# Score products on 32-row tiles, and expert outputs with w2 stationary and weighted hidden layers

## The chip, the cores and the metric

One Trainium2 chip, 8 cores, each with 2 of the 16 sequences and nothing exchanged between cores. The time is the device time of the slowest core in microseconds (us). Engines: PE is TensorE, PEld its weight loads, DVE VectorE, ACT ScalarE, POOL GpSimd, SP SyncE, whose queue issues most DMAs.

## What is computed

A transformer layer without masks: attention on a normalised x with low-rank additions to all four projections and a bias that grows with the distance of key and query, then a mixture of 8 experts of which each token takes 2.

```python
Q, K, V = (lora_linear(ln(x), W, b, A, Bm) for q, k, v)       # 16 heads of 8
scores = Q @ K.T / sqrt(8) + slope[h] * (pos_k - pos_q)        # 512 x 512 for each head
attn = softmax(scores)
x = x + ln(x) + rezero * lora_linear(attn @ V, Wo, bo, Ao, Bo)
n = ln(x)
gates, idx = top_k(softmax(n @ gate_w + gate_b), 2)
h = relu(n @ w1[e] + b1[e])                                    # 8 experts, 256 hidden
x = x + sum_e weight[token, e] * (h @ w2[e] + b2[e])
```

## The kernel before

A core takes its two sequences ("batches", b = 0, 1) one after the other. In attention the 16 heads come in G = 4 groups of J = 4, and a step is one group with one of QT = 4 blocks of 128 positions, so there are STEPS = 32 steps. Scores are computed twice. `score` makes them with queries on the partitions so that VectorE can take a maximum along each row (`take_max`, two heads, 1024 columns at once, L845). `score_t` makes them transposed, with the negated maximum already added by the product, so that ScalarE takes the exponential (`exp_tile`, L737) and the result is at once the operand of the context product (`weigh`, L552).

The maximum, the bias of distance and both parts of a split of Q and K ride in the rows of a stack of 128 rows: three parts of 32 rows (8 of each of the four heads) and then 32 rows of constants, in which each head has 8. As all four heads share the stack, each head's K is a copy `own` in which the rows of the others are multiplied with 0 (`head_mask`). These copies are built by VectorE and ScalarE for the first groups (L978, L715) and by GpSimd (L377) for the rest. Q and K are projected whole, split, and put into the stacks by DMAs of SyncE (`place_group`, L321, six for each group). The maxima of a group are transposed (`max{k}`), written in two parts (L729, L849) and placed in the stack by two DMAs of the same queue (L332).

The loop runs over SLOTS = 39 slots. In slot t TensorE issues step t's four scores and, LAG = 6 slots later, its four transposed scores, and step w - 1's four context products in one go. Each context product is 128 rows by 32 columns of the array. Scores use PSUM banks 0 to 3, transposed scores two banks in turn (four once scores are done), small passes (transposes, projections, gate logits) the single bank 7. TensorE runs all of it in the order of the program. The small passes of batch 0 stand in slots 25 to 35 (`small_in_slot`).

For the experts `hidden` makes 2 chunks of 128 hidden rows by 512 tokens, three products each (L578 to L580). ScalarE adds b1 and takes the relu (L800). `expert_out` has h as the stationary operand, 16 records of 128 columns an expert (L652), into three banks in turn, and VectorE multiplies each expert's output with its token weights and adds it (`add_expert`, L923, four times 128 columns). b2 comes as weights times b2 in a pass of its own. The first two experts' hidden layers stand in slots 36 and 37, with their relu on VectorE (L880). The token weights come from a chain of small VectorE operations (`gate_weights`, L898 to L910).

Of the kernel before, what the change touches and what calls it, by code (L numbers as in the profile page):

```python
# [27 lines left out]
P = 128  # L28
# [26 lines left out]
CONST_AT = PARTS * PART_ROWS  # L55
MAX_ROW = CONST_AT + 2
K_RING = 4

LAG = QT + 2
SLOTS = STEPS + LAG + 1  # L60
A_BANKS = 4
B_BANK, B_RING = 4, 2
CTX_BANK, SMALL_BANK = 6, 7
LATE_B = J * (STEPS - LAG)
# [3 lines left out]
ACT_OWN = 2  # L68
PROBS_RING = 2
# [5 lines left out]
EARLY_IN_SLOT = {36: 0, 37: 1}  # L75
EARLY = FC * len(EARLY_IN_SLOT)
Y_BANK, Y_RING = 4, 3
# [12 lines left out]
SMALL_AFTER_HIDDEN = {2: "ctx1_0", 7: "gate1"}  # L90
SMALL_AFTER_OUT = {2: "ctx1_1", 3: "attn1", 4: "out1", 5: "wT0", 6: "x2_1", 7: "b2_0", 10: "wT1", 12: "b2_1"}
SMALL = [n for t in range(-1, SLOTS) for n in small_in_slot(t)] + \
        [d[n] for n in range(EXPERTS) for d in (SMALL_AFTER_HIDDEN, SMALL_AFTER_OUT) if n in d]
# [7 lines left out]
WHOLE_IN_SLOT = {0: 1, 2: 2, 3: 3}  # L101

# [17 lines left out]
def layer(nc, d, out):  # L120
    with ExitStack() as ctx:
# [7 lines left out]
        small = PS[:, SMALL_BANK, :]  # L129
# [15 lines left out]
        head_mask = sb("head_mask", [P, J])  # L145
# [15 lines left out]
        own = sb("own", [P, K_RING, J, S], F32R)  # L161
# [18 lines left out]
        b1 = sb("b1", [P, E * FC])  # L180
        b2 = sb("b2", [E, C])
        wT = [sb(f"wT{b}", [E, S]) for b in range(B)]
# [13 lines left out]
        early_h = w1[:, :, :].rearrange("p e f -> p (e f)")  # L196
        h = lambda m: early_h[:, m * S:(m + 1) * S] if m < EARLY else probs[:, (m - EARLY) % H_RING // J, (m - EARLY) % J, :]
# [26 lines left out]
        mask_in, own_built_act, own_built = sem("mask_in"), sem("own_built_act"), sem("own_built")  # L224
# [10 lines left out]
        hidden_ready, early_h_ready, h_ready = sem("hidden_ready"), sem("early_h_ready"), sem("h_ready")  # L235
        y_ready, y_added = sem("y_ready"), sem("y_added")
        stored = sem("stored")

# [3 lines left out]
        def whole_bank(m):  # L242
            return PS[:, (CTX_BANK, B_BANK, B_BANK + 1, CTX_BANK)[m], :]

        def own_k(k, j):

            return own[:, k % K_RING, j, :]

        def group_built(eng, k):


            if k == 0:
                eng.wait_ge(built_dve, 4)
            else:

                if k <= ACT_OWN:
                    eng.wait_ge(own_built_act, 2 + J * k)
                else:
                    eng.wait_ge(own_built, J * (k - ACT_OWN))
# [6 lines left out]
        def chunk_bias(m):  # L266
            return b1[:, m % (E * FC):m % (E * FC) + 1]

        def h_made(eng, m):

            if m < EARLY:
                eng.wait_ge(early_h_ready, m + 1)
            else:
                eng.wait_ge(h_ready, m - EARLY + 1)

        def hidden_bank(m):
            return PS[:, B_BANK + m % B_RING if m < EARLY else m % H_BANKS, :]

        def st_bank(n):

            return PS[:, B_BANK + n % B_RING if n < LATE_B else n % A_BANKS, :]
# [5 lines left out]
        def _(sp):  # L287
# [11 lines left out]
            sp.dma_start(b1[:, :], d["b1T"]).then_inc(b_in, 16)  # L299
            sp.dma_start(b2[:, :], d["b2"]).then_inc(b_in, 16)  # L300
# [4 lines left out]
            for b in range(B):  # L305
                from_g = 1 if b == 0 else 0
                for i, stack in enumerate((Qst[b], Kst[b])):
                    sp.dma_start(stack[CONST_AT:, from_g:, :].bitcast(F32),
# [3 lines left out]
            def place_group(k):  # L312
# [3 lines left out]
                for i, (stack, parts) in enumerate(((Kst[b], (whole_hi, whole_lo, whole_hi)), (Qst[b], (whole_hi, whole_hi, whole_lo)))):  # L316
# [3 lines left out]
                    for n, part in enumerate(parts):  # L320
                        sp.dma_start(stack[PART_ROWS * n:PART_ROWS * (n + 1), g, :].bitcast(F32), part[heads, m, :].bitcast(F32))\  # L321
                          .then_inc((k_placed, q_placed)[i][k], 16)

            for k in range(1, ACT_OWN + 1):
# [780 lines left out]
```

## Time and profile before

| | |
|---|---|
| median of 3 runs | 203.43 us (203.07 to 203.68) |
| profiled execution, span of the slowest core | 201.7 us |
| spans of the eight cores | 197.2 to 201.7 us |
| TensorE, VectorE, ScalarE, GpSimd busy | 92%, 65%, 57%, 27% |

The span is the time from the first to the last instruction of a core. Of the profiled execution the page gives no time beside it; the median of the runs, which also holds what lies around the span, is 1.7 us above it. Positions in the trace are us from the span's start. A record's duration is from its start to its modelled end, so neighbouring records of one engine overlap, and distances between starts tell more than durations.

### The profile page before, as it was taken

The page shows a single profiled execution, that of the slowest core. Times are in us where ns is not written, and L with a number is a line of the kernel's source. Part 1 is how long each engine was busy: PE and PEld are TensorE (multiplying, and loading weights), DVE is VectorE, ACT ScalarE, POOL GpSimd, SP SyncE. Part 2 cuts the span into 40 slices and gives each one's busy share as a digit, 9 for nine tenths or more (in the row PEclk, how much of TensorE's full clock was granted, in tenths as well). Part 3 has the DMA queues.
Part 4 walks back from the last instruction along what each step waited for, and adds up shares of the span by engine and source line. Part 5 has one row for each costly group of instructions (what it writes and reads, how often), then busy time and mean ns, then how long its engine had stood idle before and what let it go on. Part 6 is the DMA issues. An engine that isn't in the chain of part 4 may idle for free.

```text
span 201.5 us, 2849 instructions; the slowest of 8 cores (197.2 to 201.7 us)
## 1 busy us (share of the span) xinstructions
PE 184.8 (92%) x1012; PEld 116.9 (58%) x1012; DVE 131.8 (65%) x301; ACT 115.1 (57%) x204; POOL 54.3 (27%) x41
## 2 busy tenths in 40 slices
PE   0389998699999999999999999899999999999992
PEld 0362655344544445454555453345799998988991
DVE  0963489978787687877778875733855869243343
ACT  3141758677667686676856668885344443453320
POOL 8000164283899998438000000000000000000000
PEclk9999999999999999999999999999999999999998
DMA  4879514231203002000000000000000000100001
GB/s 122 189 209 268 123 39 106 52 98 46 61 0 79 2 20 65 0 7 0 3 0 0 8 0 2 3 3 0 2 0 3 0 0 3 52 0 0 5 0 52
DMA packets 8224, 8.18 MB, mean 41 GB/s; under 512 B 1865, under 2 KB 6161, under 8 KB 8082
## 3 DMA queue, kind: packets, MB, share of 16 engines
q1 hardware_dynamic: 7696, 7.40, 14.2%
q10 hardware_dynamic: 514, 0.60, 1.1%
q8 instruction: 8, 0.13, 0.3%
q14 instruction: 6, 0.05, 0.1%
HBM read 3.67 MB, written 0.52 MB: 21 GB/s over the span
## 4 chain that ended last, share of the span: by engine, by line
PE 82%; DVE 7%; DMA 4%; ACT 2%; issue 2%; SPq 1%; DVEq 0%
PE PS L536 16%; PE PS L652 14%; PE PS L552 14%; PE PS L520 13%; PE PS L578 4%; PE PS L580 4%; PE PS L579 4%; DVE rowmax L845 4%; PE PS L433 3%; DMA LB<-in_BT 3%; PE PS L509 2%; PE PS L492 2%; PE PS L428 2%; PE PS L590 1%; ACT probs L737 1%
## 5 line engine op out<-in xcount | busy, mean ns | idle before, releaser
L845 DVE TENSOR_REDUCE rowmax<-PS 128x2 f32<-128x1024 f32 x64 | 76.0, 1219 | 20.2 <-PE PS L520 20.2
L737 ACT ACTIVATE probs<-PS 128x512 f32<-128x512 f32 x128 | 70.9, 596 | 28.9 <-PE PS L536 27.0
L536 PE MATMUL PS<-Qst,own 128*128 128x512 f32 x128 | 50.2, 435 | 1.4 <-ACT probs L737 0.7
L520 PE MATMUL PS<-own,Qst 128*128 128x512 f32 x128 | 44.0, 425 | 1.5 <-DVE rowmax L845 1.3
L536 PEld LDWEIGHTS PS<-Qst,own 128*128 128x128 f32 x128 | 22.0, 188 | 36.0 <-ACT probs L737 31.6
L377 POOL TENSOR_SCALAR own<-Kst,head_mask 128x512 fp32r<-128x512 f32 x20 | 31.0, 1567 | 15.9 <-PE PS L536 11.6
L552 PE MATMUL PS<-probs,V 128*32 128x512 f32 x256 | 34.1, 605 | 0.0
L800 ACT ACTIVATE probs<-PS,b 128x512 f32<-128x512 f32 x28 | 19.2, 688 | 21.3 <-PE PS L580 20.7
L520 PEld LDWEIGHTS PS<-own,Qst 128*128 128x128 f32 x128 | 24.2, 194 | 11.5 <-DVE rowmax L845 4.2
L923 DVE SCALAR_TENSOR_TENSOR x_in<-PS,weight,x_in 128x128 f32<-128x128 f32 x56 | 15.9, 346 | 20.1 <-PE PS L652 19.9
L652 PEld LDWEIGHTS PS<-w,probs 128*128 128x128 f32 x224 | 26.8, 192 | 1.0
L652 PE MATMUL PS<-w,probs 128*128 128x128 f32 x224 | 27.0, 275 | 0.0
L578 PE MATMUL PS<-whole_hi,w_hi 128*128 128x512 f32 x32 | 13.8, 433 | 0.0
L580 PE MATMUL PS<-whole_hi,w_lo 128*128 128x512 f32 x32 | 12.7, 397 | 0.0
L579 PE MATMUL PS<-whole_lo,w_hi 128*128 128x512 f32 x32 | 12.6, 395 | 0.0
L398 POOL TENSOR_TENSOR whole_lo<-full,whole_hi 128x512 fp32r<-128x512 f32 x4 | 5.1, 1274 | 24.2 <-ACT whole_hi L704 24.2
L552 PEld LDWEIGHTS PS<-probs,V 128*32 128x32 f32 x256 | 5.0, 108 | 9.6 <-issue 8.2
L585 PE MATMUL PS<-LB,LA 8*128 8x128 f32 x8 | 2.1, 436 | 8.3 <-DMA LB<-in_BT 8.3
L578 PEld LDWEIGHTS PS<-whole_hi,w_hi 128*128 128x128 f32 x32 | 6.0, 189 | 1.8 <-issue 0.8
L580 PEld LDWEIGHTS PS<-whole_hi,w_lo 128*128 128x128 f32 x32 | 6.0, 188 | 1.4
L585 PEld LDWEIGHTS PS<-LB,LA 8*128 8x128 f32 x8 | 1.8, 323 | 8.3 <-DMA LB<-in_BT 8.3
L579 PEld LDWEIGHTS PS<-whole_lo,w_hi 128*128 128x128 f32 x32 | 6.1, 191 | 0.8
(97 smaller groups left out, 152.5 us busy)
## 6 DMA issues: line engine op xcount, KB each, us to landing
w<-in_w SPq DMA_DIRECT2D x1, 1024.0 KB, 11.1
Kst<-whole_hi SPq DMA_DIRECT2D x14, 64.0 KB, 2.0
Qst<-whole_hi SPq DMA_DIRECT2D x14, 64.0 KB, 2.0
x_in<-in_x SPq DMA_DIRECT2D x2, 256.0 KB, 4.0
full<-in_consts ACTq DMA_DIRECT2D x1, 512.0 KB, 7.9
out<-x_in SPq DMA_DIRECT2D x2, 256.0 KB, 2.3
Kst<-whole_lo SPq DMA_DIRECT2D x7, 64.0 KB, 2.0
Qst<-whole_lo SPq DMA_DIRECT2D x7, 64.0 KB, 2.0
```

Of the source, the lines that this page charges most:

```text
L377: pool.tensor_scalar(own_k(k, j), Kst[b][:, g, :].bitcast(F32), head_mask[:, j:j + 1], None, ALU.mult)\
L520: pe.matmul(PS[:, j, :], Qst[b][:, g, q * P:(q + 1) * P], own_k(t // QT, j), start=True, stop=True)\
L536: pe.matmul(st_bank(n), own_k(w // QT, i)[:, q * P:(q + 1) * P], Qst[b][:, g, :], start=True, stop=True).then_inc(st_ready, 1)
L552: last = pe.matmul(ctx_bank[32 * j:32 * j + 32, :], values[:, at:at + 32], probs[:, w % PROBS_RING, j, :], start=first, stop=last_one)
L578: pe.matmul(bank, w1_hi[:, e, cols], x_hi[b], start=True, stop=False)
L579: pe.matmul(bank, w1_hi[:, e, cols], x_lo[b], start=False, stop=False)
L580: pe.matmul(bank, w1_lo[:, e, cols], x_hi[b], start=False, stop=True).then_inc(hidden_ready, 1)
L652: last = pe.matmul(bank[:, q * C:(q + 1) * C], h(FC * n + c)[:, q * P:(q + 1) * P], w2[:, FC * e + c, :], start=c == 0, stop=c == FC - 1)
L737: act.activation(probs[:, w % PROBS_RING, i, :], st_bank(n), ACT.Exp)\
L800: act.activation(h(m), hidden_bank(m), ACT.Relu, bias=chunk_bias(m)).then_inc(h_ready, 1)
L845: dve.reduce_max(rowmax[k % 2][:, 2 * p:2 * p + 2, q], PS[:, 2 * p:2 * p + 2, :], AX_X).then_inc(max_taken, 1)
L923: last = dve.scalar_tensor_tensor(out=acc[b][:, q, :], in0=PS[:, Y_BANK + n % Y_RING, q * C:(q + 1) * C], scalar=weight[b][:, q, e:e + 1], ...
```

## The change

**Scores.** The rows of the stack are permuted: head j has rows 32j to 32j + 31, its eight positions of each part next to one another with the constant as fourth. A score product then takes 32 rows of the array, and the masked copies `own` are gone with all that built them. The partitions that a placement writes lie 4 apart. In a slot TensorE now goes through two sides: two transposed scores (heads 2 and 3 at side 0, 0 and 1 at side 1), two scores of the other heads, and half a context product (256 of the 512 queries), which is 1.5 slots behind. The transposed scores and the small passes from slot 6 share three PSUM banks (4, 5, 7) in turn, `probs` has three steps instead of two, and there is one slot more (40). SyncE places groups 1, 2 and 3 before it waits for the first maxima.

**Experts.** VectorE makes max(h, -b1) times the token weight (`weighted_hidden`), where the weights of an expert, one row of wT, are spread over 128 partitions by a DMA (`spread`). The part b1 times w2 that this leaves out is added to b2 once (`b2p`, 16 products in slot 31). `expert_out` has w2 stationary and h moving (512 columns), adds up over all eight experts in one bank for each batch, and is turned back at the end (`y0`, `y1`) after a copy by ScalarE. No hidden layer stands in the slots any more, and wT0 stands in slot 38.

```diff
+KINDS = PARTS + 1
+HEAD_ROWS = KINDS * D
+def stack_row(j, kind, d):
+    return HEAD_ROWS * j + KINDS * d + kind
 LAG = QT + 2
-SLOTS = STEPS + LAG + 1
+SLOTS = STEPS + LAG + 2
+RING_BANKS = (4, 5, SMALL_BANK)
+B_HEADS = (2, 3, 0, 1)
-PROBS_RING = 2
+PROBS_RING = 3
...
-             29: ["out0"], 34: ["x2_0"], 35: ["gate0"]}.get(t, [])
+             29: ["out0"], 31: ["b2p"], 34: ["x2_0"], 35: ["gate0"], 38: ["wT0"]}.get(t, [])
...
-SMALL_AFTER_HIDDEN = {2: "ctx1_0", 7: "gate1"}
-SMALL_AFTER_OUT = {2: "ctx1_1", 3: "attn1", 4: "out1", 5: "wT0", 6: "x2_1", 7: "b2_0", 10: "wT1", 12: "b2_1"}
+SMALL_AFTER_HIDDEN = {0: "ctx1_0", 1: "ctx1_1", 2: "attn1", 3: "out1", 5: "x2_1", 6: "gate1", 7: "wT1"}
+SMALL_AFTER_OUT = {E + Y_LAG - 1: "y0", EXPERTS + Y_LAG - 1: "y1"}
...
-            for k in range(1, ACT_OWN + 1):
+            for k in range(1, G):
                 place_group(k)
...
-                if k == 0:
-                    for later in range(ACT_OWN + 1, G):
-                        place_group(later)
                 if k + G < GROUPS:
                     place_group(k + G)
             for b in range(B):
-                sp.wait_ge(y_added, E * (b + 1))
+                sp.wait_ge(small_emptied, small_before(f"wT{b}") + 1)
+                for e in range(E):
+                    if b:
+                        sp.wait_ge(h_ready, FC * (E * (b - 1) + e + 1))
+                    sp.dma_start(token_weights(b, e), wT[b][e:e + 1, :].unsqueeze(1).to_broadcast([1, P, S])).then_inc(spread_in[b][e], 16)
...
+            def ring_free(tile):
+                n = RING_TILES.index(tile)
+                if n < len(RING_BANKS):
+                    pe.wait_ge(hi_ready, WHOLE)
+                    pe.wait_ge(small_emptied, small_before("max0") + 1)
+                    return
+                held = RING_TILES[n - len(RING_BANKS)]
+                if held in SMALL:
+                    pe.wait_ge(small_emptied, small_before(held) + 1)
+                else:
+                    pe.wait_ge(probs_ready, held + 1)
...
+                elif name == "b2p":
+                    for m in range(E * FC):
+                        last = pe.matmul(small[0:E, 0:C], b1_apart[:, m, :], w2[:, m, :], start=m == 0, stop=m == E * FC - 1)
...
-                pe.matmul(PS[:, j, :], Qst[b][:, g, q * P:(q + 1) * P], own_k(t // QT, j), start=True, stop=True)\
+                rows = head_rows(j)
+                pe.matmul(PS[:, j, :], Qst[b][rows, g, q * P:(q + 1) * P], Kst[b][rows, g, :], start=True, stop=True)\
...
+                rows = head_rows(B_HEADS[i])
+                ring_free(J * w + i)
+                pe.matmul(st_bank(J * w + i), Kst[b][rows, g, q * P:(q + 1) * P], Qst[b][rows, g, :],
...
+                for side in range(2):
+                    if b_step:
+                        if w % QT == 0 and side == 0:
+                            k = w // QT
+                            pe.wait_ge(negmax_placed[k % 2], 32 * (k // 2 + 1))
+                        score_t(w, 2 * side)
+                        score_t(w, 2 * side + 1)
+                    if t < STEPS:
+                        score(t, 2 * side)
+                        score(t, 2 * side + 1)
+                    unit = 2 * w + side - 3
+                    if 0 <= unit < 2 * STEPS:
+                        weigh(unit // 2, unit % 2)
+                    if side == 0 and names and names[0].startswith("max"):
+                        pass_small(names.pop(0))
...
-                for q in range(QT):
-                    for c in range(FC):
-                        last = pe.matmul(bank[:, q * C:(q + 1) * C], h(FC * n + c)[:, q * P:(q + 1) * P], w2[:, FC * e + c, :],
-                                         start=c == 0, stop=c == FC - 1)
+                for c in range(FC):
+                    last = pe.matmul(bank, w2[:, FC * e + c, :], h(FC * n + c), start=False, stop=e == E - 1 and c == FC - 1)
...
+            def copy_y(b):
+                act.wait_ge(y_ready, E * (b + 1))
+                act.activation(xnT[b][:, :], y_bank(b), ACT.Copy).then_inc(y_copied, 1)
...
+                    dve.scalar_tensor_tensor(out=h(m), in0=hidden_bank(m), scalar=minus_b1[:, m % (E * FC):m % (E * FC) + 1],
+                                             in1=token_weights(b, e), op0=ALU.max, op1=ALU.mult).then_inc(h_ready, 1)
...
+            for n in range(EXPERTS):
+                if n in (0, 1):
+                    scale_ctx(1, n)
+                if n == 4:
+                    add_out(1)
+                    token_scales(X1[1:2])
+                    normalise(X1[1], xn[1], 0)
+                if n == 6:
+                    split_x(1)
+                if n == 7:
+                    gate_logits(1)
+                    gate_weights(1)
+                weighted_hidden(n)
+                if n == E + 1:
+                    finish(0)
+            finish(1)
```

## Rows read from the trace of the kernel before

**Rows 1.** The page: busy time, granted clock by slice, chain by engine.
```profile
PE 185.6 (92%) x1012; PEld 117.2 (58%) x1012; DVE 132.0 (65%) x301; ACT 115.0 (57%) x204; POOL 54.3 (27%) x41
...
PEclk9999999889999999999999999999999999999999
...
PE 79%; DVE 8%; DMA 5%; ACT 3%; issue 2%; ACTq 1%; SPq 0%; DVEq 0%
```

**Rows 2.** Groups by form: shapes and count, busy us, mean ns, idle before.
```profile
L859 DVE TENSOR_TENSOR full<-PS,inv 128x256 f32<-128x256 f32 x4 | 1.7, 424 | 0.1
...
L969 DVE SCALAR_TENSOR_TENSOR Qst<-PS,stack_bias,lo_rows_hi 128x512 fp32r<-128x512 f32 x1 | 0.8, 751 | 1.0 <-ACT lo_rows_hi L696 1.0
```

**Rows 3.** Timeline of one slot: start us, duration us, instructions, idle before.
```profile
75.02 1.06 PE L552 MATMUL PS<-probs,V 128*32 128x512 f32 x8
...
76.02 0.30 PEld L536 LDWEIGHTS PS<-Qst,own 128*128 128x128 f32 x2 [0.84 <-ACT probs L737]
76.02 0.73 PE L536 MATMUL PS<-Qst,own 128*128 128x512 f32 x2
...
76.56 2.27 ACT L737 ACTIVATE probs<-PS 128x512 f32<-128x512 f32 x4 [0.82 <-PE PS L536]
76.59 0.86 PE L520 MATMUL PS<-own,Qst 128*128 128x512 f32 x3
...
77.25 2.36 DVE L845 TENSOR_REDUCE rowmax<-PS 128x2 f32<-128x1024 f32 x2 [0.74 <-PE PS L520]
...
78.12 0.16 PEld L552 LDWEIGHTS PS<-probs,V 128*32 128x32 f32 x8 [0.25 <-issue]
```

**Rows 4.** Timeline around slot 6, where the transposed scores begin.
```profile
35.97 0.64 SPq L332 DMA_DIRECT2D Qst<-nm_lo  x1
...
37.77 0.50 PE L536 MATMUL PS<-Qst,own 128*128 128x512 f32 x1 [0.71 <-DMA Qst<-nm_lo]
...
38.51 1.22 SPq L321 DMA_DIRECT2D Qst<-whole_hi  x2
...
38.98 2.52 DVE L845 TENSOR_REDUCE rowmax<-PS 128x2 f32<-128x1024 f32 x2 [0.45 <-PE PS L520]
```

**Rows 5.** Two us: busy (records) by engine PE, PEld, DVE, ACT, POOL; clock; DMA.
```profile
38.00:40.00 2.00, 2.00 (x6) 1.42 (x6) 1.55 (x2) 0.75 (x2) 0.00 (x0) 0.59 0.48 118
```

**Rows 6.** Timeline from the last reductions to the expert loop, and the last issue.
```profile
119.36 3.55 DVE L845 TENSOR_REDUCE rowmax<-PS 128x2 f32<-128x1024 f32 x3
...
125.17 0.28 DVE L849 SCALAR_TENSOR_TENSOR nm_lo<-PS,nm_hi 16x128 fp32r<-16x128 f32 x1 [2.26 <-ACT nm_hi L729]
...
129.47 1.11 DVE L834 TENSOR_SCALAR xn<-X,nr 128x128 f32<-128x128 f32 x4
...
137.25 1.45 DVE L880 TENSOR_SCALAR w<-PS,b 128x512 f32<-128x512 f32 x2 [2.29 <-PE PS L580]
...
142.14 0.18 DVE L898 TENSOR_REDUCE tiny<-gates 128x4 f32<-128x32 f32 x1
...
142.36 0.50 PE L578 MATMUL PS<-whole_hi,w_hi 128*128 128x512 f32 x1
...
144.59 0.19 DVE L910 SCALAR_TENSOR_TENSOR weight<-rank,gates 128x32 f32<-128x32 f32 x1
...
198.98 0.38 SPq L343 DMA_DIRECT2D out<-x_in  x1
```

**Rows 7.** The chain that ended last, in order of time: start, us, what.
```profile
29.20 0.86 PE PS L509 x2
...
171.59 1.78 PE PS L652 x16
174.77 1.78 PE PS L652 x16
```

**Rows 8.** DMA issues: count, KB each, median us to landing.
```profile
x_in<-in_x SPq DMA_DIRECT2D x2, 256.0 KB, 4.5
...
out<-x_in SPq DMA_DIRECT2D x2, 256.0 KB, 2.3
```

More of the change, by code:

```diff
@@ L101, with ring_tiles, ring_bank @@
 WHOLE_IN_SLOT = {0: 1, 2: 2, 3: 3}
+def ring_tiles():
+    tiles = []
+    for t in range(LAG, SLOTS):
+        b_step = t - LAG < STEPS
+        names = small_in_slot(t)
+        if b_step:
+            tiles += [J * (t - LAG), J * (t - LAG) + 1]
+        if names and names[0].startswith("max"):
+            tiles.append(names.pop(0))
+        if b_step:
+            tiles += [J * (t - LAG) + 2, J * (t - LAG) + 3]
+        tiles += names
+    return tiles
+RING_TILES = ring_tiles()
+def ring_bank(tile):
+    return RING_BANKS[RING_TILES.index(tile) % len(RING_BANKS)]
 def head(g, j):
@@ L429, in turn, with tokens_times @@
                 return last
-            def tokens_times(srcT, w, width):
+            def tokens_times(small, srcT, w, width):
                 for q in range(QT):
@@ L463, in pass_small @@
                     fill(name)
-                    last = turn(attn)
+                    last = turn(small, attn)
                 elif kind.startswith("out"):
@@ L467, in pass_small @@
                     pe.wait_ge(weights_ready, 5)
-                    last = tokens_times(attnT, WT[:, 3, :], P)
+                    last = tokens_times(small, attnT, WT[:, 3, :], P)
                 elif kind == "x2":
@@ L471, in pass_small @@
                     pe.wait_ge(normalised, B + b + 1)
-                    last = turn(xn[b])
+                    last = turn(small, xn[b])
                 elif kind.startswith("wT"):
@@ L477, in pass_small @@
                         last = pe.transpose(small[0:E, q * P:(q + 1) * P], weight[b][:, q, :], ident[:, :])
-                elif kind == "b2":
+                elif name == "b2p":
                     fill(name)
-                    last = tokens_times(wT[b], b2[:, :], P)
+                    pe.wait_ge(b_in, 16 * 3)
+                    pe.wait_ge(w2_in, 16)
+                    for m in range(E * FC):
+                        last = pe.matmul(small[0:E, 0:C], b1_apart[:, m, :], w2[:, m, :], start=m == 0, stop=m == E * FC - 1)
+                elif kind in ("y0", "y1"):
+                    fill(name)
+                    pe.wait_ge(y_copied, b + 1)
+                    for q in range(QT):
+                        last = pe.transpose(small[:, q * P:(q + 1) * P], xnT[b][:, q * P:(q + 1) * P], ident[:, :])
                 else:
@@ L484, in pass_small @@
                     pe.wait_ge(gate_in, 16 * 2)
-                    last = tokens_times(xnT[b], gate_w[:, :], E)
+                    last = tokens_times(small, xnT[b], gate_w[:, :], E)
                 filled(last)
@@ L769, in _ @@
                     exp_tile(w, 1)
+                if t >= 15 and (t - 15) % (2 * QT) == 0:
+                    copy_ctx((t - 15) // (2 * QT))
                 if t % QT == 0 and QT <= t <= STEPS:
@@ L864, in add_out @@
                 dve.wait_ge(x1_ready, b + 1)
-                dve.tensor_tensor(X1[b][:, :, :], small.rearrange("p (q c) -> p q c", q=QT), X1[b][:, :, :], ALU.add)\
+                dve.tensor_tensor(X1[b][:, :, :], small_of(f"out{b}").rearrange("p (q c) -> p q c", q=QT), X1[b][:, :, :], ALU.add)\
                    .then_inc(small_emptied, 1)
@@ L1087 @@
     arrays["b1T"] = ffn("b1").reshape(E * FC, P).T
+    apart = np.zeros((P, E, FC, E), ffn("b1").dtype)
+    for e in range(E):
+        apart[:, e, :, e] = ffn("b1")[e].reshape(FC, P).T
+    arrays["b1_apart"] = apart.reshape(P, E * FC * E)
     arrays["w2"] = ffn("w2")
     arrays["b2"] = ffn("b2")
-    for name in ("ident", "slopes", "consts", "head_mask"):
+    for name in ("ident", "slopes", "consts"):
         arrays[name] = const[name]
```

338 lines of the change are left out of this document (120 added, 218 removed).

## The prediction, made before the change ran

> **What bounds the kernel now.** I read the page's shares first, then the chain that ended last, then one slot of the attention loop in order of time, and last the two ends of that loop. TensorE is busy 92% of the 201.7 us and carries 79% of the chain [rows 1]. A busy TensorE can still be one that waits, so the slot decides [rows 3]. From one context product (75.02) to the next (78.12) is 3.10 us: 1.00 for the four fp32 context products, then eight score products in 2.10. Score products start 0.23 apart where nothing is waited for, so 1.86 of the 2.10 is work. VectorE has two reductions a slot, 1.155 us apart back to back (the pair in 2.36 is one pitch and one full 1.20), ScalarE four exponentials 0.557 apart: 2.31 and 2.23 us. Both wait for TensorE. So in slots 6 to 31 a slot can lose at most 0.79 us before VectorE binds.
> By engine TensorE works, and VectorE stands 35% of the time [rows 1]: what matters is how long TensorE takes from one release of VectorE to the next.
>
> The stretches: VectorE's first reduction of slot 6 begins at 38.98 [rows 4], its last of slot 31 ends at T = 122.91 [rows 6]. That is 83.9 us for 26 slots. From T to the end of the span are 78.8 us; the expert loop starts at 142.36 (T + 19.5) [rows 6] and runs 3.18 us an expert, sixteen records of 0.111 us in each output product [rows 7].
>
> **Part 1, score products on 32-row tiles.** Each half slot now issues two transposed scores, two scores (four different row groups and PSUM banks), then half a context product. Terms for one half slot:
> - The exposed weight load after a change of array shape: 0.11 (two loads in 0.30 at 0.19 each give that pitch; the engine's loads are idle through all of the context product) [rows 3].
> - Four score products. Upper bound, no overlap: 4 x 0.233 = 0.93. Lower bound, full overlap: 0.24. The nearest row is the context product: four column tiles of 512 fp32 columns take 1.00 us, one whole fp32 product of that width 0.86 [rows 3, 7], so tiles run together here, and its eight loads lie in 0.16 us, so loads to different tiles do as well. I take 0.28.
> - The change to column tiles, 0.11 (0.34 from the last score to the context product against 0.233), and the half context product: 0.43 of stream and the same 0.14 over it, 0.57.
> Sum 1.07, below VectorE's 1.155: VectorE binds, and I take 1.18 for in-order hand-overs. The transposed scores need the third last ring bank; two exponentials are 1.11, so ScalarE just keeps up.
>
> Where the row shows four column tiles almost free, the Trainium skill (TensorE: Matmul & The Clock Gate, Part 3) has 3.07 times for four row tiles of 512 columns. By it the four would take 0.30 and the half slot 1.09, which leaves VectorE the bound.
>
> 52 halves x 1.18 = 61.4. Added: six negated maxima on VectorE (0.21 each) and the waits around them, 6 x 0.3 = 1.8. The small passes of batch 0 at slots 25, 26, 27, 29 hold TensorE 0.6, 0.6, 0.55 and 1.05 and wait twice some 0.75 for the scaling (0.42 plus a reciprocal [rows 2]): 4.2. The maxima's placement: filled 1.3 us into a slot, rest written at 2.6, second DMA issued at 3.3 and landed 1.8 later [rows 4], so 5.1 against two slots of 2.4 and a boundary: some 0.15 of stall, seven times, 1.0. Sum 68.4.
>
> **The SyncE queue.** Before, placement of groups 1 and 2, then the maxima of group 0 (second issue 35.97, the first transposed score released at 37.77), then group 3 [rows 4]. Now group 3 stands ahead: six issues x 0.6 = 3.7 us [rows 4]. TensorE's four first scores overlap and bring the parts some 0.8 us earlier, so the queue is free at 36.6 and the maxima land at 36.6 + 0.7 + 1.8 = 39.1, not 37.77. Slot 6's scores stand behind that product: VectorE's first reduction of slot 6 moves to 39.9. The idle stretch before it already drops the granted clock to 0.59 from 38 to 40 in this core [rows 5], that is, it spends most of it at 1.2 GHz; after a longer one I charge 1.5 us (half clock adds 0.9 a half slot for two halves, less overlap). If no core drops, nothing.
> T after = 39.9 + 68.4 + 1.5 = 109.8, 13.1 earlier.
> The masked copies of K vanish from GpSimd, ScalarE and VectorE. They are built while Q's first rows are not yet there, or slots ahead of their use, and on GpSimd (27% busy [rows 1]) nobody waits for them: nothing.
>
> **Part 2, from T to the end.** An fp32 product of 128 columns is 0.222 (16 records in 1.78 [rows 7]), of 512 columns 0.86.
> - b2p, in slot 31, is 16 products of 128 columns: 3.55 us on TensorE, from T - 1.0 to T + 2.55; the exponentials behind it starve.
> - Slot 32, with max7 behind b2p: half a slot of TensorE (1.3), the transpose 0.3, and ScalarE's and VectorE's parts of the maximum with hand-overs (0.75) have the rest written at T + 4.9; the norm behind it on VectorE is 5.4 (125.17 to 130.58 [rows 6]): T + 10.0. TensorE reaches it through slots 32 to 34 (2.4 each) at T + 10.3: no stall. Slot 35 with the gate logits to T + 15, slots 36 and 37 to T + 19.7, last exponential T + 20.
> - Early hidden layers at slots 36, 37 are gone: 2 x 1.4 return later.
> - wT0 in slot 38 now waits for the token weights: the exponential with its hand-overs, 0.3, and 2.65 us of small operations (142.14 to 144.78 [rows 6]), the wait's hand-over 0.1, give T + 23.1, so TensorE stands 2.3 us. Before, nobody on TensorE waited for them. Transposes, last half product: hidden(0) starts at T + 24.3.
> - Queue behind: wT0 copied T + 24.25, spread DMA. Not in the trace; bounds from 2.3 (a store of the same 256 KB at a quiet time) to 4.5 (a load of 256 KB in the crowd of the start [rows 8]); I take 2.7: T + 27, when VectorE reaches it after the scaling. Weighting a chunk is 0.75 [rows 2] and two together 1.45, as the early hidden chunks on VectorE [rows 6], half of TensorE's 3.13: hidden, except where the norm (4.8) or gate (3.6) of batch 1 stands before it.
> - Expert by expert: attn1 ends T + 30.1; b2 product 0.87; out(0) T + 32.7; out(1) T + 36.9 with out1; norm of batch 1 done T + 41.1, TensorE at its transposes T + 41.45, no stall; gate1 T + 46.2; hidden(7) T + 49.35; wT1 waits for token weights until T + 50.25, 0.9 of stall; out(7) T + 58.8; copy of y0 0.85 waited, transposes, T + 60.3; then eight experts x 3.15 and 0.87 less the two hidden layers done: out(15) T + 83.5.
> - Tail: copy 0.85, transposes 0.6, addition 0.8, and 2.7 from there to the end (as before, 198.98 [rows 6] to 201.7): T + 88.5.
> An expert itself gains only 16 records x 0.111 against 4 x 0.431: 0.05 us. So this stretch grows from 78.8 to 88.5, by 9.7 us: 3.6 b2p less what ScalarE catches up, 2.3, 0.9 and 0.85 waits, 2.8 hidden layers without cover, 1.5 more tail, the rest spare passes. I add 0.7 for a clock that may fall in the wait at T + 21.
> Span: 109.8 + 88.5 + 0.7 = 199.0. The profiled span of 201.7 stands 1.7 under the median 203.43; with it 200.7 us.
>
> **Rivals.**
> - PE-bound half slots (slower side). TensorE's loads of 128 columns keep their 0.11 pitch although they go to four row groups: 0.33 more, half slot 1.35 less 0.04 of overlap. For it: the two loads in 0.30 [rows 3]. Against: the loads of column tiles. It decides from 1.24 a half slot (where 52 x 0.06 eats the gain); at 1.35 the end is 200.7 + 52 x 0.17 = 209.5. A mid value of 1.25 gives 204.3.
>   The Trainium skill (TensorE: Matmul & The Clock Gate, LDWEIGHTS) has a load cost its columns whatever its rows, 107 ns for 128; the 0.11 pitch agrees, and only overlap between row groups would save the half slot.
> - The tiles don't run together at all: half slot 1.72, 52 x 0.54 = 28: 229 us. Against: the context product.
> - The clock falls in the slots, now that the array holds fewer rows and stands more: half clock gives about 2.0 a half slot, 52 x 0.8 = 42: 243. Against: the granted clock stays at 9 tenths or more in all slices but two [rows 1], the slots in which TensorE waits among them.
> - The spread DMA binds: 4.5 us instead of 3.15 an expert costs 1.35 x 14 = 19: 220; if only the first ones are late, 203 to 205.
> - Better than that: half slots at 1.16, no clock loss, no maxima stalls: 200.7 - 1.0 - 2.2 - 1.0 = 196.5.
>
> **How the numbers follow.** Forecast 0.46 (own range 198 to 204), better 0.14 (195 to 198), PE-bound 0.22 (204 to 210), tiles apart 0.06, clock 0.05, spread 0.07. The range 195.5 to 210 leaves out about 0.2. A measurement tells 0.3% from no change, 0.6 us. Faster (under 202.8): 0.14, 0.39 of the forecast and 0.02 of the rest, 0.55; within: 0.07; slower: 0.38.
>
> **What would show it.** In a slot of after: four score products starting within 0.1 us (overlap) or 0.11 apart (PE-bound); reductions 1.155 apart without idle time (VectorE binds); the last reduction near 110. At the start: the first transposed score behind a DMA at about 39. Later: wT0 released by VectorE after some 2.3 us, the sixteen b2p products in 3.5, the y passes behind ScalarE, and 88 us from the last reduction to the end. Wrong if reductions wait in each slot, if the granted clock falls in slots 8 to 31, or if weighted chunks wait for DMA.

## The result, and the profile after

The changed kernel takes 307.8 us (306.3 to 308.2, four runs) against 203.6 us of the kernel before (203.1 to 204.6, four runs): ratio 1.508, 95% interval 1.502 to 1.515. The forecast was 200.7 us with a range up to 210. In some executions the cores of a die, or of both, show a lower granted clock than in the others and take longer: medians and ranges here are of all executions, ratios of those without it. The profiled execution took 308.15 us, with spans of 294.9 to 306.0 us on the eight cores; core 0, the slowest, is the one shown.

The page of the changed kernel: busy time, then granted clock, DMA share and GB/s in 40 slices of 7.65 us, and the chain by engine. [Rows 1] has the same lines of before.

```profile
PE 214.7 (70%) x1104; PEld 102.6 (34%) x1104; DVE 132.0 (43%) x264; ACT 89.8 (29%) x168; POOL 23.5 (8%) x22
...
PEclk9999967999996687969758777865596577677675
DMA  6791321012000000001898898998689889898831
GB/s 143 202 264 35 103 72 36 23 51 56 4 3 2 2 0 2 3 3 7 27 28 27 27 35 29 28 27 26 26 27 27 27 27 35 27 27 29 32 41 34
...
DMA 36%; PE 33%; SPq 16%; DVE 6%; issue 5%; ACT 3%; POOL 1%; DVEq 0%; POOLq 0%
```

Three things stand in it. From the twentieth slice to the thirty-eighth the DMA engines are busy eight or nine tenths of the time (six in one slice) and move mostly 26 to 29 GB/s. That is a tenth of the 264 GB/s of the third slice, at the same busy share. The chain is DMA and SyncE's queue for half of the span; before it was TensorE for 79%. And the clock, which was at 9 tenths in all slices but two, falls in several places before the DMA stage begins as well.

The page's groups: the weighting of a hidden chunk on VectorE, with its idle time; and the DMA that it waits for, with the median time from issue to landing.

```profile
L890 DVE SCALAR_TENSOR_TENSOR probs<-PS,minus_b,spread 128x512 f32<-128x512 f32 x32 | 22.6, 747 | 117.4 <-issue 64.2
...
spread<-wT SPq DMA_DIRECT2D x16, 256.0 KB, 31.6
```

The median of 31.6 us counts the time in the queue. The chain in order of time shows what one of them takes by itself (start us, duration us, what):

```profile
150.68 9.59 SPq L372
160.27 0.04 issue
160.31 9.59 SPq L372
169.90 0.04 issue
169.94 9.59 SPq L372
```

L372 is the spread DMA. SyncE can issue the next one only every 9.63 us. VectorE follows at that distance:

```profile
164.23 1.41 DVE L890 SCALAR_TENSOR_TENSOR probs<-PS,minus_b,spread 128x512 f32<-128x512 f32 x2 [7.47 <-DMA spread<-wT]
173.88 1.41 DVE L890 SCALAR_TENSOR_TENSOR probs<-PS,minus_b,spread 128x512 f32<-128x512 f32 x2 [8.24 <-DMA spread<-wT]
182.95 1.41 DVE L890 SCALAR_TENSOR_TENSOR probs<-PS,minus_b,spread 128x512 f32<-128x512 f32 x2 [7.66 <-DMA spread<-wT]
```

wT of batch 0 is copied by 142.7 and the last expert's product starts at 296.9: 154.2 us for 16 experts, 9.6 us each, which is 16 transfers one behind the other and next to nothing else. 256 KB in 9.6 us is 27 GB/s. TensorE's work for an expert (3.18 us before, from [rows 7]) disappears under it.

The attention loop, in contrast, did what was forecast wherever the clock was whole. Timeline of core 0 there, weight loads left out:

```profile
50.72 4.64 DVE L847 TENSOR_REDUCE rowmax<-PS 128x2 f32<-128x1024 f32 x4 [0.45 <-PE PS L565]
...
52.27 0.50 PE L572 MATMUL PS<-Qst,Kst 32*128 32x512 f32 x2
...
52.28 0.50 PE L565 MATMUL PS<-Kst,Qst 32*128 32x512 f32 x2
...
52.71 0.64 PE L590 MATMUL PS<-probs,V 128*32 128x256 f32 x8
...
53.28 0.67 PE L572 MATMUL PS<-Qst,Kst 32*128 32x512 f32 x2
```

Four products on four row tiles (L572 twice, L565 twice) start together, and 0.44 us after the first of them the context product begins; that takes 0.57. The half slot is 1.01 us here and 1.17 the next time (the second product of each pair then starts some 0.17 later), and VectorE's four reductions lie 1.14 apart without idle time. In [rows 3] eight score products alone took 2.10 a slot, beside 1.00 of context products.

But not everywhere. Busy time by stretch (PE, PEld, DVE, ACT, POOL with records, then granted clock, DMA share, GB/s):

```profile
40.00:44.00 4.00, 3.17 (x13) 1.75 (x13) 3.40 (x4) 2.50 (x6) 3.92 (x4) 0.52 0.27 72
44.00:48.00 4.00, 4.00 (x25) 1.27 (x24) 3.54 (x4) 2.63 (x6) 3.92 (x2) 0.50 0.13 33
...
56.00:88.00 32.00, 30.86 (x327) 12.39 (x324) 31.18 (x32) 29.80 (x61) 0.00 (x0) 1.00 0.11 28
88.00:96.00 8.00, 6.43 (x68) 2.96 (x60) 6.47 (x7) 4.69 (x9) 0.00 (x0) 0.92 0.01 3
96.00:104.00 8.00, 6.88 (x45) 2.28 (x41) 4.51 (x6) 4.12 (x8) 0.00 (x0) 0.50 0.01 2
```

From 56 to 88 us the clock is whole and VectorE is busy 97% of the time: it is the bound. At 44 to 48 and 96 to 104 us the clock is at 0.50, that is, 1.2 GHz. TensorE has long waits around both:

```profile
40.67 0.86 PE L572 MATMUL PS<-Qst,Kst 32*128 32x512 f32 x2 [1.16 <-DMA Qst<-nm_lo]
...
41.64 1.23 DVE L847 TENSOR_REDUCE rowmax<-PS 128x2 f32<-128x1024 f32 x1 [0.43 <-PE PS L565]
...
93.66 0.18 PEld L572 LDWEIGHTS PS<-Qst,Kst 32*128 32x128 f32 x2 [2.05 <-DVE full L861]
...
98.60 0.29 PEld L572 LDWEIGHTS PS<-Qst,Kst 32*128 32x128 f32 x2 [2.00 <-DVE full L861]
```

The first is the wait for the row maxima at slot 6 ([rows 4]: 37.77 and 38.98 before); the other two are waits for the scaling of batch 0's context (L861) in slots 26 and 27, shown for the weight loads; the products behind them stand 1.57 and 1.12 us. By single microseconds the clock falls at about 40.1, 94.7 and 111.8 us, the third time behind a product that waits 1.4 us in slot 30 for batch 0's output. Such a wait does not always bring a fall: cores 3 and 6 have the same waits in slots 26 and 27 (3.1 us of products in all) and stay at 1.00 from 88 to 104 us. The last reduction of slot 31 ends at T = 116.0, against 122.9 in [rows 6]. So the loop gained 7 us, where 13 were forecast, and the stage behind it lost 111.

### The profile page after: what moved, and what is told of

The parts are those of the page before. It is cut to its first block, busy times and chain, and to the rows that moved or that the text cites. A ratio compares the mean times of both kernels' runs of the same rounds, so it can differ in the third digit from the quotient of the medians.

```text
span 306.0 us, 2941 instructions; the slowest of 8 cores (294.9 to 306.0 us)
## 1 busy us (share of the span) xinstructions
PE 214.7 (70%) x1104; PEld 102.6 (34%) x1104; DVE 132.0 (43%) x264; ACT 89.8 (29%) x168; POOL 23.5 (8%) x22
## 4 chain that ended last, share of the span: by engine, by line
DMA 36%; PE 33%; SPq 16%; DVE 6%; issue 5%; ACT 3%; POOL 1%; DVEq 0%; POOLq 0%
DMA spread<-wT 33%; SPq L372 12%; PE PS L572 11%; PE PS L590 11%; SPq L349 3%; DMA LB<-in_BT 2%; PE PS L522 2%; ACT probs L749 1%; PE PS L539 1%; PE PS L677 1%; PE PS L463 1%; PE PS L623 1%; POOL whole_lo L422 1%; DVE rowmax L847 1%; PE PS L468 1%
## 5 line engine op out<-in xcount | busy, mean ns | idle before, releaser
L890 DVE SCALAR_TENSOR_TENSOR probs<-PS,minus_b,spread 128x512 f32<-128x512 f32 x32 | 22.6, 747 | 117.4 <-issue 64.2
L677 PE MATMUL PS<-probs,w 128*128 128x512 f32 x64 | 46.2, 862 | 9.7 <-DVE probs L890 9.7
L611 PE MATMUL PS<-whole_hi,w_hi 128*128 128x512 f32 x32 | 20.2, 630 | 42.2 <-DVE probs L890 42.2
L590 PE MATMUL PS<-probs,V 128*32 128x256 f32 x512 | 46.6, 443 | 1.2 <-ACT full L757 1.1
L572 PE MATMUL PS<-Qst,Kst 32*128 32x512 f32 x128 | 42.4, 565 | 5.4 <-DVE full L861 2.7
L565 PE MATMUL PS<-Kst,Qst 32*128 32x512 f32 x128 | 35.2, 580 | 1.5 <-DVE rowmax L847 1.5
L572 PEld LDWEIGHTS PS<-Qst,Kst 32*128 32x128 f32 x128 | 18.3, 207 | 33.0 <-issue 12.3
L677 PEld LDWEIGHTS PS<-probs,w 128*128 128x128 f32 x64 | 17.3, 285 | 29.6 <-issue 16.1
L590 PEld LDWEIGHTS PS<-probs,V 128*32 128x32 f32 x512 | 11.1, 115 | 19.9 <-ACT probs L749 10.7
L565 PEld LDWEIGHTS PS<-Kst,Qst 32*128 32x128 f32 x128 | 13.1, 211 | 6.7 <-DVE rowmax L847 3.8
L556 PE MATMUL PS<-xnT,WT 128*128 128x512 f32 x8 | 7.2, 997 | 0.0
## 6 DMA issues: line engine op xcount, KB each, us to landing
spread<-wT SPq DMA_DIRECT2D x16, 256.0 KB, 31.6
w<-in_w SPq DMA_DIRECT2D x1, 1024.0 KB, 11.7
```

The lines of the kernel that those rows point to most:

```text
L565: pe.matmul(PS[:, j, :], Qst[b][rows, g, q * P:(q + 1) * P], Kst[b][rows, g, :], start=True, stop=True)\
L572: pe.matmul(st_bank(J * w + i), Kst[b][rows, g, q * P:(q + 1) * P], Qst[b][rows, g, :], start=True, stop=True).then_inc(st_ready, 1)
L590: last = pe.matmul(ctx_bank[32 * j:32 * j + 32, queries], values[:, at:at + 32], probs[:, w % PROBS_RING, j, queries], start=first, stop=l ...
L611: pe.matmul(bank, w1_hi[:, e, cols], x_hi[b], start=True, stop=False)
L677: last = pe.matmul(bank, w2[:, FC * e + c, :], h(FC * n + c), start=False, stop=e == E - 1 and c == FC - 1)
L890: dve.scalar_tensor_tensor(out=h(m), in0=hidden_bank(m), scalar=minus_b1[:, m % (E * FC):m % (E * FC) + 1], in1=token_weights(b, e), op0=A ...
```

## The experiments

Times are medians, and the kernel before, run beside them, took 203.5 to 204.1 us (202.9 beside the two runs with one execution).

**1. Is it the one source row?** The spread DMA reads 128 partitions, same bytes, same number of transfers.

```diff
-sp.dma_start(token_weights(b, e), wT[b][e:e + 1, :].unsqueeze(1).to_broadcast([1, P, S]))
+sp.dma_start(token_weights(b, e), whole_hi[:, 2 + b, :].bitcast(F32))
```

> The changed kernel, but each spread DMA reads 128 different partitions of a tile already in SBUF instead of one row 128 times (the weights are then wrong numbers; nothing else is left out). Bytes, pieces of 2 KB, queue and destination stay. Theory A, all pieces read from one source partition and that is what takes 9.6 us for 256 KB: each DMA takes 2.3 to 3 us, the expert loop runs at 3.1 to 3.3 us an expert and the whole takes 205 to 212 us. Theory B, the cost is of the pieces or of the destination: 9.6 us a DMA as before and 306 us.

Measured: 210.3 us (210.0 to 210.5), 97.5 us less. The DMA row and the clock:

```profile
PEclk9999999655999999997579599859999999999997
...
spread<-whole_hi SPq DMA_DIRECT2D x16, 256.0 KB, 2.6
```

2.6 us to landing, where 2.7 had been assumed. From the last reduction to the end of the span the eight cores take 88.1 to 90.2 us; the forecast had 88.5. So the source is the cause, and the rest of the forecast for that stage holds once it is gone.

**2. Is the price one of pieces or of bytes?** The same DMA in two halves of 256 columns, so that the pieces are half as long and twice as many.

```diff
+for half in range(2):
+    at = slice(half * HALF, (half + 1) * HALF)
+    sp.dma_start(token_weights(b, e)[:, at], wT[b][e:e + 1, at].unsqueeze(1).to_broadcast([1, P, HALF]))
```

> The changed kernel, but each spread is two DMAs of 256 columns: the same bytes from the same partition in twice as many pieces of 1 KB. Theory A1, the source partition gives so many bytes per us (27 GB/s): two times 4.8 us, 304 to 312 us in all. Theory A2, each piece costs 1.2 us of a DMA engine whatever its size: two times 9.6 us and some 440 to 460 us.

Measured: 307.9 us (307.6 to 308.2), no difference. The median to landing falls from 31.6 to 17.6 us with half the bytes, and the rate stays at 27 GB/s:

```profile
spread<-wT SPq DMA_DIRECT2D x32, 128.0 KB, 17.6
```

Twice the pieces cost nothing, so bytes are what is paid for.

**3. One partition, or its neighbourhood?** Four source rows, each read 32 times, once from partitions 0 to 3 and once from 0, 4, 8 and 12.

```diff
+whole_hi[0:4, 2 + b, :].bitcast(F32).unsqueeze(1).to_broadcast([4, P // 4, S])      # four_near
+whole_hi[0:16:4, 2 + b, :].bitcast(F32).unsqueeze(1).to_broadcast([4, P // 4, S])   # four_apart
```

> The changed kernel with the spread DMA reading four SBUF rows, of partitions 0, 1, 2 and 3, each 32 times, instead of one row 128 times (the token weights are then not the right ones; timing only). Same 128 pieces of 2 KB. What it tells apart: is the limit of 27 GB/s one of a single partition or of the group of neighbouring partitions that share a way out to the DMA engines? The Trainium skill (SBUF - State Buffer, Door 1: The DMA port swizzle) puts partitions 0 to 3 on one of 16 ports, each worth some 27 GB/s. Theory P (port): nothing changes, 9.6 us a transfer, 27 GB/s in the expert stage, 307 us. Theory R (row, that is, one partition): four partitions give four times the rate, 2.4 us of transfer and 4 to 5 us to landing; the kernel then ends where the version with the healthy spread did, 208 to 214 us.

> The same with partitions 0, 4, 8 and 12 as the four rows (again timing only): four partitions as before, the same pieces and the same split over engines, only their distance differs. By the Trainium skill (SBUF - State Buffer, Door 1: The DMA port swizzle) these lie on four ports. Theory P (port): four times the rate, some 2.4 us of transfer and 4 to 5 us to landing, under the 3.15 us an expert takes, so 208 to 214 us. Theory R (one partition): the same as the run with partitions 0 to 3, whatever that is. Should both stay at 307 us, the limit lies elsewhere (in how a DMA with few source rows is dealt to the engines).

Measured: 322.1 us with neighbours, 212.8 us with the rows apart (one execution each, for a difference of 109 us). DMA share and GB/s by slice, neighbours first, then apart:

```profile
DMA  7872311101000000002222222222222222232211
GB/s 151 242 189 57 92 51 51 46 21 43 2 5 0 2 2 3 3 2 25 25 25 25 28 25 25 25 26 26 25 25 25 26 25 25 25 52 25 26 23 33
```

```profile
DMA  6879223310111110000000000000222102233001
GB/s 124 192 199 307 64 62 104 86 53 28 51 44 37 44 37 6 2 3 3 0 3 0 3 0 5 5 0 38 99 102 99 63 0 80 99 115 124 34 0 50
```

Four partitions side by side give 25 GB/s, no more than one (a little less: VectorE's chunks follow every 10.3 us there, and the 14 us over the changed kernel were not expected); four with a distance of 4 give 99 to 102 in the full slices of the first batch. Both keep some two tenths of the DMA engines busy, so by this measure the pieces are dealt to the engines alike in both, and that is not what differs. Partitions 0 to 3 share one way out. That settles it for the group, not for the single partition.

The Trainium skill (SBUF — State Buffer, Door 1: The DMA port swizzle) has this rule: a DMA's rate follows how many of SBUF's 16 ports its partitions reach, 27.2 GB/s for each, and four neighbouring partitions share a port. By it 256 KB from one partition take 9.6 us, an estimate worked out from the 27.2, and from partitions 0, 4, 8 and 12 a quarter of that, some 109 GB/s. The traces agree on the first (9.6 us) and nearly on the second (99 to 102 GB/s).

**4. A spread that does not read SBUF.** wT goes to DRAM once for each batch (16 KB), and each spread reads its row from there.

```diff
+sp.dma_start(d["scratch"][b], wT[b][:, :]).then_inc(scratch_out, 16)
+sp.wait_ge(scratch_out, 16 * (b + 1))
-sp.dma_start(token_weights(b, e), wT[b][e:e + 1, :].unsqueeze(1).to_broadcast([1, P, S]))
+sp.dma_start(token_weights(b, e), d["scratch"][b, e:e + 1, :].broadcast_to([P, S]))
```

> The changed kernel, but the turned weights are first stored to DRAM (16 KB) and each spread reads its row there 128 times. Theory A: 2.5 to 4 us a spread, TensorE bound again behind one more hop of some 2.5 us for each batch, 205 to 213 us: still slower than before, by the waits and the two hidden layers without cover that the prediction lists. Theory B: 300 us or more.

Measured: 213.4 us (212.7 to 215.7), ratio 1.052 [1.043, 1.061]; 94.4 us less than the changed kernel.

```profile
spread<-scratch SPq DMA_DIRECT2D x16, 256.0 KB, 5.7
```

The landing takes longer than the 2.5 to 4 us expected, and the median lies just above the expected 205 to 213; VectorE waits for a spread once, for 3.9 us (core 5). The whole change with a spread that costs little is still 5% slower than before (3% by the medians of run 1). What is left is not the spread, so the two parts were taken apart.

**5. Part 1 alone,** with the expert stage of before.

> Part 1 alone: scores on 32-row tiles, ring of three banks, placement of group 3 ahead of the first maxima, with the expert phase of the kernel before (h stationary, weights and sum on VectorE, two early hidden layers in slots 36 and 37). If the attention loop is worth what the changed kernel's trace shows (last reduction near 116 instead of 122.9, slots of 2.2 us at full clock) and the tail is as before (79 us, less some 2 for the slots behind it): 193 to 198 us. If the gain is given back when the tail waits for the same VectorE chain: 199 to 203.

Measured: 208.1 us, five executions from 202.7 to 211.2, on both sides of the kernel before, so no ratio is given. The expectation missed: no faster than before. The profiled execution has cores from 190.3 to 204.8 us, all with the same program. On the slowest, core 0, by stretch (columns as above):

```profile
36.00:48.00 12.00, 8.49 (x43) 3.60 (x43) 8.61 (x9) 5.39 (x11) 10.98 (x6) 0.50 0.23 60
48.00:88.00 40.00, 38.85 (x408) 15.40 (x408) 38.77 (x38) 36.48 (x73) 0.00 (x0) 0.99 0.12 33
...
100.00:117.00 17.00, 15.67 (x107) 5.98 (x106) 10.62 (x11) 9.82 (x19) 0.00 (x0) 0.61 0.01 2
117.00:140.00 23.00, 23.00 (x121) 9.05 (x119) 7.33 (x32) 11.72 (x22) 0.00 (x0) 0.50 0.01 2
140.00:204.00 64.00, 60.89 (x447) 53.20 (x446) 34.31 (x141) 24.70 (x39) 0.00 (x0) 0.99 0.03 9
```

The clock falls around the waits and then does not come back for a long time: from 117 to 140 us TensorE has work in every microsecond by its records, and runs at 1.2 GHz throughout. From its last reduction to its end this core takes 87.9 us; another (190.3 us in all) takes 79.1, and in the kernel before all eight take 78.7 or 78.8. So the low clock goes with 9 us more for this core in that stage alone.

**6. The maxima's place in SyncE's queue.** Group 3 is placed behind the first maxima, as before the change.

```diff
-for k in range(1, G):
+for k in range(1, G - 1):
     place_group(k)
...
+if k == 0:
+    place_group(G - 1)
```

> Part 1 alone, with group 3 placed behind the first maxima as in the kernel before. The prediction charged the moved placement 1.3 us and a fall of the clock at slot 6. Theory C (the granted clock falls in the waits and comes back late in the thin slots, and that makes the spread of 190 to 205 us over the cores of part 1 alone): first transposed score some 1 to 2 us earlier, the waits of slots 26 and 27 unchanged, so cores still between 189 and 204 us and the time 200 to 208. Theory D (the waits themselves cost what they last): 2 us less on every core.

Measured: 205.5 us (200.9 to 209.7). The ranges of this run and the last overlap; the medians are 2.5 us apart, and this can't be told from chance. The traces can tell what the order does at slot 6. The first transposed score waits for the maxima's DMA, here in core 0 of run 5 and core 1 of this run:

```profile
40.14 0.86 PE L550 MATMUL PS<-Qst,Kst 32*128 32x512 f32 x2 [2.89 <-DMA Qst<-nm_lo]
...
36.02 0.86 PE L552 MATMUL PS<-Qst,Kst 32*128 32x512 f32 x2 [0.73 <-DMA Qst<-nm_lo]
```

This wait is 1.2 to 2.9 us on the eight cores of run 5 and 0.4 to 0.8 in this one, and counted from each core's first reduction the product starts at 15.8 us there and at 13.8 here (medians of the eight cores): 2 us, as Theory C had it. The clock falls all the same, to 0.50 to 0.71 from 36 to 44 us, so a shorter wait does not prevent the fall at slot 6. From 88 to 104 us six cores fall (0.68 to 0.91); the other two, 4 and 6, stay at 1.00, fall in the last slots instead (0.60 and 0.62 from 117 to 140 us) and take 87.9 us from T to the end.

**7. The wait for the scaling.** In VectorE's loop scale_ctx(0, ·) and add_out(0) move ahead of the slot's two reductions, so that TensorE's next pass finds its operand made.

```diff
 for t in range(SLOTS):
+    if t in (26, 27):
+        scale_ctx(0, t - 26)
+    if t == 30:
+        add_out(0)
     if t < STEPS:
...
-    if t in (26, 27):
-        scale_ctx(0, t - 26)
-    if t == 30:
-        add_out(0)
```

> The same, and VectorE scales batch 0's context (slots 26, 27) and adds its output (slot 30) ahead of the slot's first maximum instead of behind it, so that the ring bank of that pass is free when TensorE wants it. Theory C: the waits of 1.6 and 2.0 us there shrink to under 0.8, the clock stays at full in more cores, the slowest core comes down to 192 to 198 us. Theory D: 3 us less on every core, the slowest core still near 200.

Measured: **194.8 us** (194.1 to 197.7), ratio 0.955 [0.947, 0.964]: the fastest kernel of the study, 4.5% under the one before. The first of the two waits, 2.05 us for the loads and 1.57 for the products in the changed kernel, is 0.72 and 0.24 here (core 2), and no product waits longer than that for the scaling or the output on any core:

```profile
87.95 0.42 DVE L849 TENSOR_TENSOR full<-PS,inv 128x256 f32<-128x256 f32 x1
...
88.42 0.18 PEld L552 LDWEIGHTS PS<-Qst,Kst 32*128 32x128 f32 x2 [0.72 <-DVE full L849]
88.42 0.50 PE L552 MATMUL PS<-Qst,Kst 32*128 32x512 f32 x2 [0.24 <-DVE full L849]
```

The products' waits that the four moved lines can shorten were 1.6, 1.1 to 1.5 and 1.4 us (the last in slot 30), 4.1 to 4.5 us in all, and yet the median falls by 10.7 from run 6, whose executions all lie above these. The clock is the likely rest: all eight cores stay at 1.00 from 88 to 104 us, where six of run 6 did not. On the page of the slowest core no slice falls in slots 25 to 30 (near the middle of the line) any more; what remains are the falls at slot 6 and in the last slots.

```profile
PEclk9999999755558999999999999558999999999999
```

T lies at 101.5 to 109.1 us on the eight cores. Six of them take 78.9 or 79.0 us from T to the end, as before; the two whose clock falls in the last slots take 83.2, and one of these sets the time.

**8. Holding the clock with filler products.** To the kernel of 7, products whose result nobody reads are added in the thin places: 22 of them (three a side in slots 4 and 5, four ahead of slot 6, one a side in slots 33 to 35), then 16, spread more evenly. Both kernels also make TensorE wait before slot 4 for parts of the projections and at the end of slot 32 for the last maxima, so that the fillers find their banks free.

```diff
+def filler(bank, times):
+    for _ in range(times):
+        pe.matmul(PS[:, bank, :], Kst[0][:, 0, 0:P], Kst[0][:, 0, :], start=True, stop=True)
```

> The same with filler products (128 rows by 512 columns, results never read): three a side in slots 4 and 5, four ahead of slot 6, one a side in slots 33 to 35. They add 22 products or 5 us of work to TensorE, partly in its waits. Theory C: the granted clock of slots 6 to 9 stays at 2.4 GHz and the last slots no longer stay at 1.2 GHz, so the slowest core gains 4 us or more on the run without fillers: 188 to 194 us. Theory D: more work, 0 to 3 us slower.

> Part 1 alone with the placement and the scaling of the last runs, and fewer fillers: one a side behind the scores of slots 4 and 5, two ahead of slot 6, one a side in slots 6 and 7 (where no context product runs yet), one a side in slots 33 to 35; 16 in all, 3.7 us of work. The earlier fillers held the clock in slots 4 to 6 but cost 2 to 4 us before slot 6 and let it fall in slot 7. Theory C: the clock stays at 2.4 GHz from slot 5 on in most cores, last reduction 80 to 84 us after the first, time 187 to 192. Theory D: no better than 194.8.

Measured: 197.2 us (195.2 to 198.6), ratio 0.967 [0.959, 0.976], and 199.4 us (193.6 to 201.0). Both missed as remedies. In the first the clock is whole from 36 to 44 us in seven cores (0.95 in the eighth; 0.50 to 0.56 without fillers), and falls on four of them between 44 and 64, where slots 6 and 7 have no context products yet. The fillers and their waits also cost time: the first transposed score starts 18.1 us behind the first reduction, against 13.9 in run 7 (medians of the cores). In the best execution of the second, four cores keep 1.00 throughout and take 178.8 to 187.4 us, but another is at 0.956 and takes 191.8. The clock can be held by more work in these places, but the time is that of the core on which it is not held. Less waiting did more than more work.

**9. Part 2's price with a healthy spread.** The kernel of 7 with part 2, its spread through DRAM as in 4. It differs from 4 by the orders of 6 and 7 alone, and from 7 by part 2 alone, with its way through DRAM.

> Both parts, the weights spread from DRAM, group 3 placed behind the first maxima, batch 0 scaled and added ahead of the maxima. It differs from the best run of part 1 alone (194.8) in part 2 only. By the prediction's terms part 2 costs 10 us of tail (16 products for b2, the wait for the token weights, two hidden layers without cover, the y passes), less 0.05 an expert, and one hop of 2.5 us more for the DRAM: 203 to 209 us. If part 2 with a healthy spread is worth something: under 195.

Measured: 204.5 us (202.4 to 209.5, ten executions), ratio 1.000 [0.995, 1.004], as expected. Against 4: 8.9 us less, the price of the three waits and of the placement, with what they do to the clock. Against 7: 9.7 us more (9.0 by the two ratios), the price of part 2 and its way through DRAM. From T to the end its three least disturbed cores take 88.7, 89.1 and 89.3 us, where before it was 78.8; the other five take 89.8 to 97.8.

## Why the prediction was wrong, point by point

- **The step that failed** is "Queue behind: wT0 copied T + 24.25, spread DMA. Not in the trace; bounds from 2.3 [...] to 4.5 [...]; I take 2.7". It measured 9.6 us a transfer (11.7 from issue to landing for the first). Both bounding rows [rows 8] move 256 KB between DRAM and 128 partitions; the new transfer reads one partition 128 times. The byte count was matched and the shape of the source was not. With 9.6 in place of 2.7 it no longer hides under the 3.15 us of an expert, and 16 x 9.6 = 154 us become the stage. Of the 107 us between forecast and result, runs 1 and 4 give 94 to 98 to this step.
- The rival "The spread DMA binds" had the right mechanism and the wrong size: 4.5 us an expert, 220 us, a chance of 0.07. A true price of 9.6 in the same formula is (9.6 - 3.15) x 14 = 90 us on top of 200.7, near 291. No row of before had such a source, and the dearest row there was (4.5) was taken for a bound, so the rival stopped at 220 and lay outside the stated range with its 0.07.
- **The clock** was the second miss, of 5 to 10 us. Charged were 1.5 us at slot 6 and 0.7 behind T; it fell from slot 6 on (to slot 9 in core 0, to about slot 12 in core 2), in most cores again in slots 26 to 30, and in the last slots. The argument against this rival was the clock of the kernel before, 9 tenths in all slices but two, "the slots in which TensorE waits among them". That is evidence on full slots. After the change the slots are thin (four products at once, then a stand), and the clock, once down, comes back late. T came at 116.0 in place of 109.8.
- **The waits for the scaling** were forecast at "some 0.75" twice, and the products stood 1.57 and 1.12 us (the loads 2.05 and 2.00). A third of the same kind, 1.4 us in slot 30 behind add_out, had no term at all. VectorE, now the bound, has a reduction of 1.2 us in front of the scaling, which a VectorE with idle time had not. It was counted as a wait for work and should have been a wait for a place in the queue.
- **Right: the overlap.** Forecast 1.07 a half slot for TensorE and 1.155 for VectorE; measured 1.01 and 1.17 in turn for TensorE, 1.09 on average, 1.14 for VectorE, with VectorE the bound and the context product 0.57 as worked out. The rivals "PE-bound half slots" and "tiles apart" are out.
- **Right in direction: SyncE's order.** The maxima's product was forecast behind a DMA at 39.1, 1.3 later than before, and starts at 40.67, in a core that begins 0.5 us later: 1.1 us under-estimated there. Counted from the first reduction it starts at 15.8 us, against 14.2 before (medians of the eight cores), 1.6 later; run 6 takes 2 us off. But the fall of the clock, which was tied to a longer wait there, comes in run 6 without it.
- **Right: the stage from T to the end, but for the spread.** Forecast 88.5 us; 88.1 to 90.2 in run 1, 88.7 to 89.3 in run 9, and a difference of 9.7 us by medians between 7 and 9, where 9.7 was forecast. That the two agree to a tenth is luck: run 9 has the way through DRAM, which was not in the forecast, and both medians hold what the clock does. Two of its terms in the changed kernel:

```profile
115.53 5.18 PE L522 MATMUL PS<-w,b_apart 128*8 128x128 f32 x32
...
141.51 0.60 PE L515 MATMUL PS<-ident,weight 128*8 128x128 f32 x4 [1.80 <-DVE weight L933]
...
142.60 0.50 PE L611 MATMUL PS<-whole_hi,w_hi 128*128 128x512 f32 x1
```

  The sixteen b2p products (two records each) take 5.18 us for a forecast 3.55 in this core, whose clock is at 0.50 up to about 118.6 us; in four others they take 3.65, so the term was right at full clock. wT0 waits 1.80 us (2.3 forecast). The first hidden layer begins at T + 26.6 instead of T + 24.3.

So the change is two changes. Part 1 is worth about 9 us once its three new waits and the moved placement are gone. Part 2 costs about 10 with a healthy spread and about 100 with this one (307.8 against run 5's 208.1). What stays open: why the clock comes back soon in one place (in the kernel before, 0.79 and 0.78 in the two stretches of 4 us from 36 us, and whole after that) and not within 23 us in another; why some cores keep the clock through waits with which others lose it; and how much of run 7's gain over run 6 is waiting and how much is clock, beyond the 4.1 to 4.5 us of waits.

## What to carry to other kernels

A DMA is priced by what it reads and writes, not by its bytes alone: before a broadcast out of SBUF goes into an inner loop, ask how many partitions it reads and how far apart they lie. When a stage gets so short that another engine binds, look at every wait that TensorE has on that engine, since each now stands behind its queue, and move the small operation that is waited for ahead of the long ones. And judge a thinner stage's clock by a thin stage, never by the full one that it replaces.

## What the runs showed of the hardware

- A DMA that reads one SBUF partition moves 27 GB/s, however it is cut: 9.6 us for 256 KB. From partitions 0 to 3 it is 25 GB/s, from 0, 4, 8 and 12 it is 99 to 102, and from 128 partitions the transfer lands 2.6 us after its issue. The same row out of DRAM lands after 5.7. A busy share of nine tenths on the DMA engines says nothing on the rate: it stood beside 27 GB/s and beside 264.
- Four products on row tiles of 32 in four banks start within 0.01 us of each other at full clock (52.27 and 52.28), and their weight loads as well; in the next half slot the second of each pair starts some 0.17 later.
- The granted clock stayed at 0.50 for 23 us in which TensorE was busy all the time by its records (run 5, 117 to 140 us). The Trainium skill (TensorE: Matmul & The Clock Gate, Part 1) says that "the default state is throttled, and activity releases the throttle". The falls around waits agree with it; what was missing in those 23 us the trace does not show.
- The same waits bring a fall in one core and not in another: products of run 6 stood 2.7 to 3.1 us for the scaling on all eight cores, and from 88 to 104 us six had a clock of 0.68 to 0.91 and two of 1.00.
- With a clock that falls, eight cores with one program ended 14.5 us apart in one execution (190.3 to 204.8 us in run 5; 197.2 to 201.7 in the kernel before), and the metric takes the last.
